# Group loop of a two-branch cross-attention kernel: from 14 uneven steps to a ten-step modulo schedule

## The diff under test

The fourteen steps become ten. Each step has one text score pair, one gram product, and in most of them one query chunk of g + 1 and one score tile pair of g + 1, with output chunks set between the tiles of a pair. Output chunks 0 and 1 belong to group g - 1 and chunks 2 to 4 to group g - 2. The last pair's gram product, the last sums and the statistics of a group come in the next group's pass. The maxima are turned in the last step. Projection and output share one PSUM bank, score tiles have one, the spread has one, the values have one. Queries go to the stack, and residuals and results to and from memory, chunk by chunk. All low parts of the exponentials and of the attention output are made by GpSimd. Two values chunks go through a spare buffer, and the image scores through one more copy. The buffers of the exponentials shrink from 3 to 2 and from 6 to 5. At the ends, passes 16 and 17 replace the separate last part. In the diff, `nb` is None where no next group exists, `tb` where no previous one does.

```diff
-EBUF = 3
-DVE_PAIRS = (9,)
-EDGE_DVE_PAIRS = (1, 5, 7, 9)
-RING = 6
-Q_STEP = (0, 0, 1, 2, 3)
-S_STEP, S_LATE = (1, 2, 3, 4), 4
-WEXP_STEP, WEIGHT_STEP, TURN_STEP, MAX_STEP = 1, 2, 3, 5
-SPREAD_STEP = (4, 4, 5, 6, 7)
-ATTHI_STEP = (5, 6, 7, 7, 7)
-ATTLO_STEP = (6, 8, 8, 9, 9)
-LATE = 1
-LAST_OUT_STEP = (10, 11, 13, 13, 13)
-OUT_STEP = (9, 10, 11, 13, 13)
-VALUE_STEP = (6, 8, 10, 12, 12)
-VCOPY_STEP = (7, 9, 11, 12, 13)
-XHI_STEP, XLO_STEP, STAT_STEP, TURNSTAT_STEP = 9, 10, 12, 13
-STEPS = 14
+EBUF, LBUF = 2, 2
+RING = 5
+SPARE = 2
+STEPS = PAIRS
...
-        spread_ps = bank[0:4]
+        spread_ps = bank[1]
         score_ps = bank[2:4]
-        value_ps = [t[:, 0:TOK] for t in bank[2:4]]
+        value_ps = bank[3][:, 0:TOK]
         st_ps = bank[4:6]
         gram_ps = bank[6]
         stat_ps = bank[7][:, 0:TOK]
-        turn_ps = bank[7][:, TOK:2 * TOK]
-        max_ps = bank[3][0:HEADS, 0:TOK]
+        turn_ps = bank[1][:, 0:TOK]
+        max_ps = bank[2][0:HEADS, 0:TOK]
...
+        def schedule(body, between=None):
+            def batch(g):
+                return g // GB if 0 <= g < G else None
+            def one(g):
+                body(g, batch(g), batch(g + 1), batch(g - 1), 0 <= g - 2 < G)
+            one(0)
+            if between:
+                between()
+            one(1)
+            return one
+        STACKED = 16 * 3 * (KC - 1)
+        MAXIMA = 16 * 2
+        LOOPS = ((2, GB - 1), (GB + 1, G - 1))
+        def run(eng, body, between=None):
+            one = schedule(body, between)
+            for b, (start, stop) in enumerate(LOOPS):
+                with eng.Fori(start, stop) as g:
+                    body(g, b, b, b, True)
+                one(stop)
+                if b + 1 < B:
+                    one(stop + 1)
+            for g in (G, G + 1):
+                one(g)
...
+            def body(g, b, nb, tb, two):
+                def queries(c):
+                    if nb is not None:
+                        if c < KC - 1:
+                            after(sp, "s_done", g, KC * TT, (KC + c) * TT + 1)
+                        else:
+                            after(sp, "st_done", g, PAIRS, PAIRS)
+                        load_queries(c)
                 if nb is not None:
                     after(sp, "xhi_done", g, 1, 2)
                     after(sp, "xlo_done", g, 1, 2)
                     load_x(g + 2)
                 if tb is not None:
+                    load_residual(g - 1, 0)
+                    load_residual(g - 1, 1)
+                queries(0)
+                if two:
+                    store(g - 2, 2)
+                queries(1)
+                if tb is not None:
+                    load_residual(g - 1, 2)
+                if two:
+                    store(g - 2, 3)
+                queries(2)
+                if tb is not None:
+                    load_residual(g - 1, 3)
+                if two:
+                    store(g - 2, 4)
+                queries(3)
+                if tb is not None:
+                    load_residual(g - 1, 4)
+                    store(g - 1, 0)
+                queries(4)
                 if nb is not None:
                     load_maxima(g + 1)
                 if tb is not None:
+                    store(g - 1, 1)
             def between():
                 sp.wait_ge(s["wolo_done"], 1)
+            run(sp, body, between)
...
+            def next_q(h, c):
+                after(pe, "qlo_done", h, KC, c)
+                if c <= 3:
+                    after(pe, "fin_done", h - 3, KC, c + 2)
+                q_chunk(h, c)
+            def next_scores(h, b, c, t):
+                after(pe, "s_read", h, KC * TT, c * TT + t)
+                if c == 0 and t == 0:
+                    after(pe, "mtlo_done", h, 1, 0)
+                scores(h, b, c, t)
...
                 if p == 0:
                     after(pe, "stack_loaded", g, STACKED, STACKED)
-                after(pe, "exp_done", g, PAIRS, max(p - 1, 0))
+                    after(pe, "max_loaded", g, MAXIMA, MAXIMA)
+                if p == PAIRS - 2:
+                    after(pe, "last_loaded", g, 16 * 3, 16 * 3)
+                after(pe, "exp_done", g, PAIRS, p - 1)
...
-                after(pe, f"elo_done{p}", g, 1, 1)
+                after(pe, "elo_done", g, PAIRS, p + 1)
                 after(pe, "prod_done", g, PAIRS, p)
...
-            def spread(h, tb, c, banks):
+            def spread(h, tb, c):
                 if c == 0:
                     after(pe, "wthi_done", h, 1, 1)
                     after(pe, "wtlo_done", h, 1, 1)
-                if c >= banks:
-                    after(pe, "att_done", h, KC, c - banks + 1)
-                elif c < 2:
-                    after(pe, ("fin_even", "fin_odd")[c], h, (2, 3)[c], 0)
-                else:
-                    after(pe, "value_copied", h, KC, KC)
-                out = spread_ps[c % banks]
+                after(pe, "att_done", h, KC, c)
+                out = spread_ps
                 cols = slice(c * P, (c + 1) * P)
                 nc.tensor.matmul(out[:, 0:TOK], zsel[:, c, :], wT_hi[:, :], start=True, stop=True)
                 three(out[:, TOK:2 * TOK], ipv_hi[tb][:, cols], ipv_lo[tb][:, cols], wT_hi[:, :], wT_lo[:, :], True, True)\
                     .then_inc(s["spread_done"], 1)
-            def out_chunk(h, c):
+            def out_chunk(h, c, q=None):
                 if c == 0:
                     after(pe, "attlo_done", h, KC, KC)
-                    pe.wait_ge(s["wolo_done"], 1)
-                if c >= 2:
-                    after(pe, ("fin_odd", "fin_even")[c % 2], h, (3, 2)[c % 2], c // 2)
+                after(pe, "fin_done", h, KC, c)
+                if q is not None:
+                    after(pe, "qlo_done", q[0], KC, q[1])
                 cols = slice(c * P, (c + 1) * P)
                 for k in range(KC):
-                    mm = three(proj_ps[(c + 1) % 2], wo_hi[:, k, cols], wo_lo[:, k, cols], att_hi[:, k, :],
+                    mm = three(proj_ps[0], wo_hi[:, k, cols], wo_lo[:, k, cols], att_hi[:, k, :],
                                att_lo[:, k, :], k == 0, k == KC - 1)
...
+            def body(g, b, nb, tb, two):
+                q = lambda n: (g + 1, n) if nb is not None else None
+                def st(p):
+                    if b is not None:
                         st_pair(g, b, p)
+                def gram(p):
+                    if b is not None:
+                        gram_pair(g, b, p)
+                def sums(c):
+                    if b is not None:
+                        sums_and_values(g, b, c)
+                def project(c):
+                    if nb is not None:
+                        next_q(g + 1, c)
+                def score(c, t):
+                    if nb is not None:
+                        next_scores(g + 1, nb, c, t)
+                def image(c):
+                    if tb is not None:
+                        spread(g - 1, tb, c)
+                def output(c, n):
+                    if two and c >= 2:
+                        out_chunk(g - 2, c, q(n))
+                    if tb is not None and c < 2:
+                        out_chunk(g - 1, c, q(n))
+                st(0)
+                project(0)
+                if tb is not None:
+                    gram_pair(g - 1, tb, PAIRS - 1)
+                st(1)
+                score(0, 0)
+                output(2, 1)
+                if tb is not None:
+                    sums_and_values(g - 1, tb, KC - 1)
+                score(0, 1)
+                gram(0)
+                st(2)
+                project(1)
+                if tb is not None:
+                    turn_stat(g - 1)
+                gram(1)
+                st(3)
+                score(1, 0)
+                output(3, 2)
+                sums(0)
+                score(1, 1)
+                gram(2)
+                st(4)
+                project(2)
+                gram(3)
+                st(5)
+                score(2, 0)
+                output(4, 3)
+                if tb is not None:
+                    turn_weights(g - 1)
+                sums(1)
+                score(2, 1)
+                image(0)
+                gram(4)
+                st(6)
+                image(1)
+                project(3)
+                image(2)
+                gram(5)
+                st(7)
+                score(3, 0)
+                image(3)
+                project(4)
+                image(4)
+                sums(2)
+                score(3, 1)
+                gram(6)
+                st(8)
+                score(4, 0)
+                gram(7)
+                score(4, 1)
+                output(0, KC)
+                if nb is not None:
+                    turn_max(g + 1)
+                st(9)
+                output(1, KC)
+                sums(3)
+                gram(8)
+            run(pe, body)
...
+                exps(0)
+                queries(0)
+                exps(1)
```

(224 more changed lines are left out.)

345 lines of the change are left out of this document (132 added, 213 removed).

## What the kernel has to compute

```python
# x (2, 2048, 640); context: 73 text rows and 4 image rows of 1024; 20 heads of 32
q = heads(x @ W_q); k_t = heads(text @ W_k); v_t = heads(text @ W_v)
probs_t = softmax(einsum('bhsd,bhtd->bhst', q, k_t) * scale)
text_out = einsum('bhst,bhtd->bhsd', probs_t, v_t)
attn_scores = einsum('bhsd,bhnd->bhsn', q, heads(ip @ W_k_ip)) * scale
qsem = l2norm(einsum('bhst,bte->bhse', probs_t, text))
sem = einsum('bhse,bne->bhsn', qsem, l2norm(ip))
probs_ip = softmax(attn_scores + 0.5 * sem) * spatial_mask
ip_out = einsum('bhsn,bhnd->bhsd', probs_ip, heads(ip @ W_v_ip))
out = (text_out + ip_out) @ W_out + b_out + x
```

## The kernel as it stood

| | before |
|---|---|
| median of 3 runs | 798.47 us (796.6 to 802.82) |
| profiled execution, its time | 798.32 us |
| profiled execution, its span | 796.5 us |
| granted TensorE clock, mean | 0.939 |
| TensorE matmul busy | 731.8 us, 92% |
| VectorE busy | 518.9 us, 65% |
| ScalarE busy | 345.1 us, 43% |
| GpSimd busy | 216.5 us, 27% |
| DMA | 80.22 MB, mean 101 GB/s |

### Its profile

One profiled execution on the slowest core, in us unless ns is written; L12 is line 12 of the kernel. 1 busy time (PEld: TensorE's weight loads), 2 busy tenths in 40 slices (PEclk: granted clock), 3 DMA queues, 4 the chain that ended last, 5 costly groups with the idle time before them and its releaser, 6 DMA issues.

```text
span 796.5 us, 17017 instructions
## 1 busy us (share of the span) xinstructions
PE 731.8 (92%) x5700; PEld 600.2 (75%) x5700; DVE 518.9 (65%) x1287; ACT 345.1 (43%) x827; POOL 216.5 (27%) x206
## 2 busy tenths in 40 slices
PE   7895989999999999999999999999999999995976
PEld 7784748786878687878878787878687878873566
DVE  3623557586776768685768675776768685856553
ACT  2321545445453636253635454453626353543301
POOL 7311304232232414140414232322414140422100
PEclk9897959999999999999999999999999999996588
DMA  9899252738383645536464637383654545372011
GB/s 363 321 121 180 37 88 62 85 99 101 99 101 99 83 117 64 120 61 93 96 85 108 79 114 88 99 101 99 78 121 61 113 69 71 102 85 66 1 37 64
DMA packets 52352, 80.22 MB, mean 101 GB/s; under 512 B 7000, under 2 KB 39000, under 8 KB 51424
## 3 DMA queue, kind: packets, MB, share of 16 engines
q1 hardware_dynamic: 52320, 79.80, 52.6%
HBM read 36.07 MB, written 10.49 MB: 58 GB/s over the span
## 4 chain that ended last, share of the span: by engine, by line
PE 73%; DVE 15%; issue 6%; DMA 4%; ACT 1%; DVEq 1%; SPq 0%
PE bank L344 17%; PE bank L346 15%; PE bank L345 15%; PE bank L467 6%; PE bank L481 5%; DVE prod L869 5%; PE bank L428 3%; DMA w_tmp<-Wk_ip_dram 3%; PE bank L430 2%; PE bank L429 2%; PE bank L448 2%; DMA stack<-mT 1%; PE bank L542 1%; DVE q_lo L793 1%; DVE tmp L781 1%
## 5 line engine op out<-in xcount | busy, mean ns | idle before, releaser
L1147 POOL TENSOR_TENSOR e_lo<-expT,e_hi 73x512 fp32r<-73x512 f32 x138 | 182.9, 1325 | 492.2 <-ACT e_hi L620 473.9
L869 DVE TENSOR_TENSOR prod<-bank,expT 78x512 f32<-78x512 f32 x160 | 109.7, 686 | 86.0 <-PE bank L346 85.9
L670 ACT ACTIVATE expT<-bank 73x512 f32<-73x512 f32 x160 | 94.6, 591 | 97.1 <-PE bank L448 74.6
L344 PE MATMUL bank<-att_hi,wo_lo 128*128 128x256 f32 x400 | 117.5, 294 | 2.7 <-DVE att_lo L793 2.7
L344 PE MATMUL bank<-x_hi,wq_lo 128*128 128x256 f32 x400 | 116.2, 290 | 0.5 <-DVE q_lo L793 0.5
L345 PE MATMUL bank<-att_lo,wo_hi 128*128 128x256 f32 x400 | 115.8, 290 | 0.0
L346 PE MATMUL bank<-att_hi,wo_hi 128*128 128x256 f32 x400 | 115.6, 289 | 0.0
L345 PE MATMUL bank<-x_lo,wq_hi 128*128 128x256 f32 x400 | 114.9, 287 | 0.0
L346 PE MATMUL bank<-x_hi,wq_hi 128*128 128x256 f32 x400 | 114.6, 287 | 0.0
L620 ACT ACTIVATE e_hi<-expT 73x512 fp32r<-73x512 f32 x160 | 100.3, 627 | 3.2
L344 PE MATMUL bank<-e_hi,gram_lo 73*78 73x512 f32 x160 | 71.7, 448 | 23.0 <-DVE prod L869 21.4
(11 more groups left out here) (138 smaller groups left out, 1358.0 us busy)
## 6 DMA issues: line engine op xcount, KB each, us to landing
stack<-q_hi SPq DMA_DIRECT2D x32, 384.0 KB
x_in<-xT_dram SPq DMA_DIRECT2D x17, 640.0 KB, 5.1
y<-xT_dram SPq DMA_DIRECT2D x16, 640.0 KB, 4.6
yT_dram<-y SPq DMA_DIRECT2D x16, 640.0 KB, 4.0
stack<-q_hi SPq DMA_DIRECT2D x32, 256.0 KB
stack<-q_lo SPq DMA_DIRECT2D x16, 384.0 KB
stack<-q_lo SPq DMA_DIRECT2D x16, 256.0 KB
w_tmp<-Wk_dram SPq DMA_DIRECT2D x2, 1280.0 KB, 8.0
```

Source lines behind the costliest of these rows:

```text
L344: nc.tensor.matmul(out, w_lo, v_hi, start=start, stop=False)
L670: act.activation(expT[0:T, p % RING, :, :], st_ps[p % 2][0:T, :].rearrange("p (a s) -> p a s", a=2), ACT.Exp, scale=SCALE).then_inc(s["exp ...
L869: dve.tensor_tensor(prod[:, p % 2, :, :], gram_ps[0:UROWS, :].rearrange("p (a s) -> p a s", a=2), expT[0:UROWS, p % RING, :, :], ALU.mult) ...
L1147: pool.tensor_tensor(e_lo[:, p % EBUF, :, :], expT[0:T, p % RING, :, :], e_hi[:, p % EBUF, :, :].bitcast(F32), ALU.subtract).then_inc(s[f" ...
```

## Forecast, written ahead of the run

The prediction took the loop to be bound by TensorE. Net +1 us a group gave +14 us; 798 + 14 + 3, shrunk a little towards no change, made 811 us, range 775 to 840.

## Timing with the edit

The kernel now needs 13.8% more time.

The changed kernel takes 911.78 us (median of 4 runs, 910.88 to 912.05) against 800.64 us for the kernel before in the same call (796.6 to 807.56). The ratio is 1.138 (95% interval 1.129 to 1.146): slower by 111 us, outside the range that was given.

The account below looks back on a forecast made before the run.

Parts of the forecast that it names:

- up to 3 us a group recovered: TensorE's gram and score bank waits fill with projection chunks: up to 3 us x 14 groups, about 40 us.
- 3 us lost to the late maxima: At each group's start TensorE waits about 3 us, as the maxima's copies land near 7 us, with about 4 us work left.
- 1 us lost to VectorE: Roots, reciprocals and logits in the first three steps precede query splits that a single projection bank awaits: another 1 us.
- 3 to 4 us net lost in the drain: In the drain, one bank for spreads and outputs adds about 5 us; the smaller last store returns 1 to 2.

## Review

### Why the prediction failed: the new waits were seen, but sized at half

**What was forecast.** 811 us (775 to 840), slower by 13; measured 912 against 801. The direction was right, the size wrong by a factor of about eight, and the time lies outside the range. The sum was: up to 3 us a group recovered, 3 us lost to the late maxima, 1 us lost to VectorE, and 3 to 4 us net lost in the drain, the part behind the last group. That was +1 us a group; measured were +7.1 on average and +8.3 in most groups. Three terms failed. The wait for the maxima (3 us) lacked the slow clock behind it: 4.6 us in the group looked at. VectorE's 1 us was 3.4 us. And of the 3 us to be recovered the trace shows next to nothing.

**Main cause.** The changed kernel's group takes 50.3 us instead of 43.2 on average, and two things account for nearly all of it. First, the maxima of the next group are copied last in the SyncE queue, behind a store and three query copies, and TensorE stands still for them and then runs at half clock. With the maxima copied first (and split into their high and low parts ahead of the tenth exponential) the kernel took 858 us, 53 less. Second, VectorE's chain from statistics to image weights stands ahead of a query split that TensorE needs, and two of its operations are stretched in nearly every group by subtractions that GpSimd runs at that time. With those subtractions cut to one column for three head pairs (whose gram products then use partly stale low parts) the kernel took 870 us, 42 less. With both edits it took 811, 100.6 of the 111 us back. With the Newton operations (the refinement of the inverse square root on VectorE) left out besides it took 803, which is the time before (ratio 1.0005, 0.997 to 1.004). In part that equality comes from the ends: the first fourteen groups averaged 43.6 us against 42.9, and the last interval took 34.7 us against 47.8.

**The wait for the maxima: right place, right size, priced without the clock.** The forecast was a wait of about 3 us at each group's start, from a count of the queue's issues of 0.65 and 0.8 us. Measured in one group: last issue at 413.46, TensorE free near 413.9, next text score at 416.48, a wait of 2.6 us. But it was priced as a pure wait. TensorE then ran 4.9 us at a granted clock of 0.50, and a query chunk took 3.21 us instead of 1.76 and a gram product 1.28 instead of 0.70: 2.0 us more. Copied first, the wait and the slow clock at this place both vanished (1.00 in the 7.4 us from the same point on), and a group became 3.7 us shorter. It was not the full 4.6, as in most groups the clock then fell for a shorter stretch behind the next wait (0.50 in 3.4 us, 416.9 to 420.3); the mean clock from 250 to 700 us rose from 0.93 to 0.97. The step that failed is the term "a new wait of about 3 us": it lacked the clock.

**VectorE's chain: named, and sized at 1 us instead of over 3.** The forecast put 1 us on the roots, reciprocals and logits that stand in front of the query splits. Measured: the shift that starts the roots took 0.99 us (0.18 before) and the addition in the logits 1.29 us (0.33 before), each until a GpSimd subtraction of 1.29 us ended. The Trainium skill, SBUF — State Buffer, Who interferes with whom, says that VectorE and GpSimd share a pair of SBUF ports under an exclusive lock, which a VectorE operation with two SBUF inputs or in a two-port mode needs. The trace agrees for the addition, which has two SBUF inputs, and does not speak against it for the shift, which has one: they fell to 0.325 and 0.17 us once the subtractions over them were short. Which mode the shift ran in, no run shows. The kernel before had stretches of nearly the same sum: its last subtraction of the logits averaged 1.00 us (0.32 in the changed kernel) and a copy of weights 0.85 (0.19). Yet no wait of TensorE for this chain stands in its trace. So what the change added is above all the place: with one PSUM bank for projections and outputs, TensorE now stops for what the chain delays. No run gave the projections a second bank. The forecast also missed ScalarE's part: the third query split stood behind the exponential of the logits, so TensorE's score wait (2.4 us in the group looked at) was the sum of two queues. Output chunk 3's addition, behind the roots, cost another 1.0 us: together 3.4 us.

**Which part of the chain binds.** Taking 2.1 us of Newton operations out alone gave 909 us (904.9 to 913.5), no more than 3 less. The wait for the output addition went (10.8 to 1.5 us between 250 and 700), but the mean granted clock fell from 0.93 to 0.91 there, which took part of it back. The wait for the query split stayed, since the Newton operations lie ahead of the third pair's VectorE product, which has to wait for TensorE anyway. Moving the third query split ahead of the logits on both engines changed nothing (858.0 for 858.4 us with the maxima first); the wait moved from the scores to the turned weights. So for this wait the length behind that product counts. With the subtractions cut short it fell by 1.0 us a group (2.3 to 1.3), as much as the one operation there that was stretched in nearly every group, the logits' addition. That the stretch ahead of the product counts only for the output addition is argued from this and not shown alone.

**What the schedule recovered.** The forecast was 2 to 3 us a group. From one group's last gram matmul (413.74) to the next group's (464.32) there are 50.6 us. Without the wait for the maxima (2.6), the slow clock (2.0), the score wait (2.4) and the late output addition (1.0) that leaves 42.6 us, against 42.9 in the kernel before: about 0.3 us recovered. It is an estimate from one group and no run isolates it. The kernel with both main edits took 44.2 us in most groups at full clock, so the shorter waits left over (1.3 us for the query split) eat more than that.

**The drain.** Forecast 3 to 4 us more, measured 4.2 us behind the last statistics copy (38.9 for 34.7). The size agrees. Its two parts, the single bank and the smaller last store, were not measured apart, and the last interval ahead of that copy became 9.8 us shorter (38.0 for 47.8), which the forecast did not have. Another 3.2 us lie ahead of the first statistics copy; no run looked into them.

### What to carry to other kernels

A result that is made last in one pass and read first in the next has the shortest way of all: put its copy at the head of its queue, ahead of stores and of copies that are needed later, and give what makes it the first place on its engine too. A wait of TensorE that recurs costs more than its length when the clock falls behind it: here 2.6 us of waiting cost 4.6 in the group looked at, and taking it away gave 3.7 us a group, as the clock then fell behind another wait. With both long waits shortened it stayed at 1.00 from 250 to 700 us. Before small VectorE operations are put into a tight chain, see what GpSimd runs at that time, and price them by what they last under it, not alone.

### What the runs showed of the hardware that was not expected

- A VectorE operation of 0.17 to 0.33 us lasted 0.99 to 1.30 us when a GpSimd subtraction of 1.29 us was under way; each ended within 0.2 us of it. One is a shift with one SBUF input (0.99), the other an addition with two (1.29). A reduction kept its time: in the kernel before, one at 256.75 took 0.31 us, as ever, with a GpSimd subtraction under way from 256.23 to 257.51.
- The granted clock fell to 0.50 behind an idle stretch of 2.4 us at a group's start and stayed there for 4.9 us, with TensorE busy throughout. Behind a wait of 2.3 us in the same group (438.4 to 440.7) it did not fall; behind the same wait one group later (488.0 to 490.3) it did, to 0.52 in the 3.5 us that followed. In the kernel without Newton operations it fell behind this wait of 2.2 us too (0.71, then 0.64, from 430.7 to 436.0). So an idle stretch of that length costs clock at some times and not at others, and an edit at one wait can move the slow clock to another: with the maxima copied first it fell behind the query split's wait in most groups.
